# A prologue with raw tiles in SBUF, chunk 0 in three passes, and 18 extra products on TensorE

### What is the reference?

```python
def _L0_conv_ref(x, Wt, bt, Wd, bd):      # x (8, 192, 64, 64), LATENT = 96, N = 4096
    t = jnp.einsum('bchw,oc->bohw', x, Wt) + bt[None, :, None, None]
    Q, V, K = t[:, :LATENT], t[:, LATENT:2 * LATENT], t[:, 2 * LATENT:]
    Qf, Vf, Kf = (a.reshape(B, LATENT, N) for a in (Q, V, K))
    score = jnp.einsum('bcq,bck->bqk', Qf, Kf) / RDK
    index = jax.nn.softmax(score, axis=1)                  # over the queries q
    out = jnp.einsum('bcq,bqk->bck', Vf, index).reshape(B, LATENT, H, W)
    return jnp.einsum('bchw,oc->bohw', out, Wd) + bd[None, :, None, None] + x
```

### What was edited?

The statistics are three columns instead of seven, so that q, k and v share one bound. Fourteen projection tiles come before the statistics on TensorE instead of eleven. Of them and the later ones, 18 are copied to SBUF unscaled ("raw", in the place of x chunks that are used up) and split from there. The two constant rows of q come by DMA. Tiles are cut into pieces between the first maximum products. Chunk 0 is three passes of 8, 12 and 12 query tiles, and its remaining 52 maxima are spread evenly over 14 pairs. Only k5, k6 and k7 are made behind the first scores. GpSimd's low part of x waits for VectorE's. Products of ones are run, 12 ahead of the first tile and 6 inside it.

```diff
+    WARM = 12
+    WARM_BETWEEN = 6
-    FIRST_QB = 2
-    PASSES = [(0, 0, KT * FIRST_QB), (0, KT * FIRST_QB, QT)] + [(c, 0, QT) for c in range(1, CHUNKS)]
+    FIRST_QBS = (0, 2, 5, CHUNKS)
+    FIRST = len(FIRST_QBS) - 1
+    PASSES = [(0, KT * a, KT * b) for a, b in zip(FIRST_QBS, FIRST_QBS[1:])] + [(c, 0, QT) for c in range(1, CHUNKS)]
...
+    RAW = [(name[0], int(name[1:])) for name in "v0 v1 q2 v2 q3 v3 q4 v4 q5 v5 k1 k2 q6 v6 q7 v7 k3 k4".split()]
+    RAW_BANK = "m0 m1 a0 m0 a1 m1 a0 m0 a1 m1 a0 a1 a0 a1 a0 a1 a0 a1".split()
...
+    Y_AT = {(0, 2): ("v", 2), (0, 6): ("v", 3),
+            (1, 1): ("v", 4), (1, 5): ("v", 5), (1, 9): ("v", 6),
+            (2, 1): ("v", 7),
+            (3, 6): ("k", 5), (3, 11): ("k", 6), (3, 16): ("k", 7)}
...
+    RAW_HI_AT = {(0, 0): ("q", 5), (0, 2): ("q", 6), (0, 4): ("q", 7), (0, 6): ("k", 1), (2, 3): ("k", 2),
+                 (2, 8): ("k", 3), (3, 2): ("k", 4)}
+    RAW_COPY_AT = {(1, 0): ("q", 5), (1, 2): ("q", 6), (1, 4): ("q", 7), (1, 7): ("k", 1), (2, 4): ("k", 2),
+                   (2, 9): ("k", 3), (3, 3): ("k", 4)}
...
+    early = [(p, n) for p in range(1, FIRST) for n in range(BASE[p + 1] - BASE[p])] + [(FIRST, n) for n in range(MAXES)]
+    early = early[EARLY_MAXES:]
+    early_pairs = [(p, r) for p in range(FIRST) for r in range(0, BASE[p + 1] - BASE[p], 2)][:-AHEAD]
+    for i, (p, r) in enumerate(early_pairs):
+        MAX_AT[p][r] = early[i * len(early) // len(early_pairs):(i + 1) * len(early) // len(early_pairs)]
...
@@ sync
+                if j == 4:
+                    sp.wait_ge(row_const_set, 1)
+                    rows = q_hi[L:LS, :].rearrange("r (j n) -> r j n", n=CHUNK)
+                    sp.dma_start(rows, row_const[:, :].unsqueeze(1).broadcast_to([2, CHUNKS, CHUNK]))\
+                        .then_inc(q_rows_in, 16)
@@ gpsimd
             for j in range(CHUNKS):
                 pool.wait_ge(x_hi_done, 2 * j + 1)
-                if j == 0:
-                    pool.wait_ge(x_ones_set, 1)
+                if j >= 1:
+                    pool.wait_ge(xb_lo_done, j + 1)
                 nc.gpsimd.tensor_tensor(x_lo[:, j, 0, :], x_stage[:, j, 0, :], x_hi[:, j, 0, :], ALU.subtract)\
...
-            nc.gpsimd.memset(q_hi[L:LS, :], 2.0 ** ROW_LOG).then_inc(columns_set, 1)
...
+            copied_v_lo(0)
+
+            pool.wait_ge(max_rows_done, 2)
+            for i in range(2, 5):
+                copy_lo("q", i)
+            copied_v_lo(1)
+            for g in range(4):
+                pool_lo(g)
...
@@ tensor
+            def multiply_ones(count):
+                for _ in range(count):
+                    nc.tensor.matmul(y_bank[:, 0:P], ones[:, :], ones[:, :], start=True, stop=True)
...
+            pe.wait_ge(columns_set, 1)
+            multiply_ones(WARM)
+            for kind, i in (("k", 0), ("q", 0), ("v", 0), ("q", 1), ("v", 1), ("q", 2), ("v", 2), ("q", 3), ("v", 3),
+                            ("q", 4), ("v", 4), ("q", 5), ("v", 5), ("k", 1)):
+                make_tile(kind, i)
+            turn_stats()
+            make_tile("k", 2)
+            spread_stats()
+            make_tile("q", 6)
             make_tile("v", 6)
...
             max_product(0, 0)
             max_product(0, 1)
+            make_tile("q", 7, 0, 2)
+            max_product(0, 2)
+            make_tile("q", 7, 2, 4)
+            max_product(0, 3)
+            make_tile("q", 7, 4, 5)
             turn_v(0)
...
@@ scalar
-            for part in range(2):
-                split_x(0, part)
-            for j in range(1, CHUNKS):
+            for j in range(CHUNKS):
                 for part in range(2):
                     split_x(j, part)
-                if j >= 2:
-                    v_to_sbuf(j - 2)
...
+                if j >= 3:
+                    raw_to_sbuf(*RAW[j - 3])
+            for kind, i in RAW[CHUNKS - 3:RAW.index(("q", 6))]:
+                raw_to_sbuf(kind, i)
             act.wait_ge(scale_step, HALVES_KNOWN)
+            nc.scalar.reg_load(half_scale, to_half[0:1, 0:1].bitcast(I32))
             tile_hi("k", 0)
             tile_hi("q", 0)
+            raw_to_sbuf("q", 6)
             tile_hi("q", 1)
-            tile_hi("q", 2)
+            raw_to_sbuf("v", 6)
+            raw_hi("q", 2)
+            raw_hi("q", 3)
             turned_v_hi(0)
...
@@ vector
             x_all_maximum()
-            xb_lo(CHUNKS - 1)
             find_scales()
+            for n in range(4):
+                take_max(0, n)
             held_lo("k", 0)
-            take_max(0, 0)
-            take_max(0, 1)
-            held_lo("q", 0)
-            for n in range(2, KT * FIRST_QB):
+            for n in range(4, KT * FIRST_QBS[1]):
                 take_max(0, n)
             join_max(0)
             split_max(0)
+            held_lo("q", 0)
             held_lo("q", 1)
```

More of the change, by code:

```diff
@@ L95, in attention_conv_kernel @@
     MAX_AT = [{} for _ in PASSES]
[L96 to L102, removed]
+    early = [(p, n) for p in range(1, FIRST) for n in range(BASE[p + 1] - BASE[p])] + [(FIRST, n) for n in range(MAXES)]
[3 more added lines that the diff above has]
+        MAX_AT[p][r] = early[i * len(early) // len(early_pairs):(i + 1) * len(early) // len(early_pairs)]
+    for p in range(FIRST - 1, LAST_PASS - 1):
         end = BASE[p + 1] - BASE[p]
@@ L106, in attention_conv_kernel @@
             MAX_AT[at[0]][at[1]] = [(p + 2, 2 * i), (p + 2, 2 * i + 1)]
-    JOIN_AT = [BASE[1] - 1] + [BASE[p + 1] - BASE[p] - 2 * AHEAD - 1 for p in range(1, LAST_PASS)]
+    JOIN_AT = [BASE[p + 1] - BASE[p] - 2 * AHEAD - 1 for p in range(LAST_PASS)]
     def maxima_at(p, r):
         due = MAX_AT[p].get(r - r % 2, ())
-        if p == 0:
-            return (due[0:1], due[1:2], due[4:5]) if r % 2 == 0 else (due[2:3], due[3:4], due[5:])
-        return due[r % 2:r % 2 + 1], (), due[2:] if r % 2 else ()
+        return due[r % 2:r % 2 + 1], due[2 + r % 2:3] if r % 2 == 0 else due[3:]
     POOL_LO = list(range(BASE[1]))
-    POOL_BEHIND = {("k", 2): [0], ("k", 3): [1, 2], ("k", 4): [3, 4], ("v", 2): [5, 6]}
     TURN_AT = [QT - 8] * LAST_PASS + [6]
@@ L155, in attention_conv_kernel @@
         stat_max = sb("stat_max", [P, 1])
[L156 to L160, removed]
+        stat_diag = sb("stat_diag", [P, 3])
+        stat_all = sb("stat_all", [P, 3])
+        bound = sb("bound", [P, 1])
+        inverse_bound = sb("inverse_bound", [P, 1])
+        to_half = sb("to_half", [P, 1])
+        v_to_half = sb("v_to_half", [P, 1])
         v_power = sb("v_power", [P, 1])
@@ L361, in _ @@
                     sp.dma_start(ident[:, :], identity).then_inc(ident_in, 16)
+                if j == 4:
[3 more added lines that the diff above has]
+                        .then_inc(q_rows_in, 16)
             sp.dma_start(wd_in[:, :], wd).then_inc(wd_landed, 16)
             sp.wait_ge(tile_hi_done, 1)
-            sp.dma_start(k_hi[0:L, pass_cols(1)], k_hi[0:L, pass_cols(0)]).then_inc(keys_again, 16)
+            for p in range(1, FIRST):
+                sp.dma_start(k_hi[0:L, pass_cols(p)], k_hi[0:L, pass_cols(0)]).then_inc(keys_again, 16)
             move_max_rows(0)
             load_x_res(0)
-            move_max_rows(1)
+            for p in range(1, FIRST):
+                move_max_rows(p)
             for c in range(CHUNKS):
                 if c + 1 < CHUNKS:
-                    move_max_rows(c + 2)
+                    move_max_rows(c + FIRST)
                 if c >= 1:
@@ L415, in copied_v_lo @@
                                         ALU.subtract).then_inc(v_lo_done, 1)
[L417 to L422, removed]
             def pool_lo(g):
@@ L427, in pool_lo @@
                                         ALU.subtract).then_inc(pool_lo_done, 1)
[L429 to L454, removed]
@@ L455, in _, with first_parts @@
-            copied_v_lo(CHUNKS - 1)
+            def first_parts(p):
+                for half in range(2):
+                    pool.wait_ge(acc_out[half], p + 1)
+                nc.gpsimd.tensor_tensor(acc_first[:, p, :, 0:L], acc_first[:, p, :, 0:L], acc_first[:, p, :, L + 1:V2],
+                                        ALU.add).then_inc(first_joined, 1)
+            copied_v_lo(0)
+            pool.wait_ge(max_rows_done, 2)
+            for i in range(2, 5):
+                copy_lo("q", i)
@@ new lines, in _ @@
+            copied_v_lo(1)
+            for g in range(4):
+                pool_lo(g)
+            copied_v_lo(2)
+            for g in range(4, 8):
+                pool_lo(g)
+            copied_v_lo(3)
+            first_parts(0)
+            copy_lo("q", 5)
+            copied_v_lo(4)
+            copy_lo("q", 6)
+            copy_lo("q", 7)
+            copied_v_lo(5)
+            copy_lo("k", 1)
+            copied_v_lo(6)
+            pool.wait_ge(wd_landed, 16)
+            pool.wait_ge(scale_step, V_POWER_KNOWN)
@@ new lines, in _ @@
+            nc.gpsimd.tensor_tensor(wd_in[0:L, :], wd_in[0:L, :], v_power[0:L, :].broadcast_to([L, C]), ALU.mult)\
```

(125 more changed lines are left out.)

268 lines of the change are left out of this document (112 added, 156 removed).

### What does the profiler show before the change?

One profiled execution on the slowest core, in us unless ns is written; L12 is line 12 of the kernel. 1 busy time (PEld: TensorE's weight loads), 2 busy tenths in 40 slices (PEclk: granted clock), 3 DMA queues, 4 the chain that ended last, 5 costly groups with the idle time before them and its releaser, 6 DMA issues.

```text
span 434.3 us, 10474 instructions; the slowest of 8 cores (432.5 to 434.3 us)
## 1 busy us (share of the span) xinstructions
PE 410.5 (95%) x3324; PEld 268.6 (62%) x3324; DVE 368.6 (85%) x626; ACT 317.0 (73%) x608; POOL 64.9 (15%) x66
## 2 busy tenths in 40 slices
PE   3778898999999999999999999999999999999995
PEld 1444355665666666666666666666666666666664
DVE  4986786998888999899988998899889998976655
ACT  4738657787887677776877687767777777778893
POOL 5555664112310000000100010001000000000000
PEclk9896999999999999999999999999999999999999
DMA  7700100000000020001100020001000200011201
GB/s 189 240 3 9 37 2 2 2 0 2 2 2 2 0 62 15 2 2 37 38 2 2 20 57 0 2 20 57 2 2 0 76 2 2 2 38 39 72 2 38
DMA packets 9314, 11.75 MB, mean 27 GB/s; under 512 B 3340, under 2 KB 4334, under 8 KB 9262
## 3 DMA queue, kind: packets, MB, share of 16 engines
q1 hardware_dynamic: 9074, 10.89, 9.1%
q10 hardware_dynamic: 188, 0.19, 0.2%
HBM read 7.81 MB, written 3.15 MB: 25 GB/s over the span
## 4 chain that ended last, share of the span: by engine, by line
PE 82%; DVE 8%; issue 4%; DMA 2%; ACT 1%; SPq 1%; DVEq 0%; ACTq 0%
PE acc_bank L615 28%; PE s_bank L590 12%; PE s_bank L578 12%; PE m_bank L496 12%; PE s_bank L579 12%; DVE part_max L906 4%; DVE x_part_max L928 2%; DMA x_stage<-x_parts 2%; PE y_bank L663 1%; PE y_bank L665 1%; PE y_bank L664 1%; PE y_bank L651 1%; DVE p_lo L1025 1%; DVE x_lo L952 1%; DMA k_hi<-max_rows 0%
## 5 line engine op out<-in xcount | busy, mean ns | idle before, releaser
L815 ACT ACTIVATE p_hi<-s_bank 128x512 f16<-128x512 f32 x255 | 151.5, 594 | 87.3 <-PE s_bank L590 87.0
L1025 DVE TENSOR_TENSOR p_lo<-s_bank,p_hi 128x512 f16<-128x512 f32 x247 | 169.3, 685 | 36.8 <-ACT s_bank L823 35.4
L906 DVE TENSOR_REDUCE part_max<-m_bank 128x1 f32<-128x512 f32 x256 | 172.9, 680 | 13.6 <-PE m_bank L496 12.7
L823 ACT ACTIVATE s_bank<-s_bank 128x512 f32<-128x512 f32 x247 | 147.4, 597 | 0.0
L615 PE MATMUL acc_bank<-v_ops,p_hi 128*128 128x193 f16 x1024 | 145.7, 246 | 0.0
L615 PE MATMUL acc_bank<-v_ops,p_lo 128*128 128x97 f16 x1024 | 139.9, 207 | 0.2 <-DVE p_lo L1025 0.2
L615 PEld LDWEIGHTS acc_bank<-v_ops,p_lo 128*128 128x128 f16 x1024 | 98.8, 97 | 16.1 <-issue 4.8
L615 PEld LDWEIGHTS acc_bank<-v_ops,p_hi 128*128 128x128 f16 x1024 | 100.0, 98 | 13.0 <-issue 0.7
L496 PE MATMUL m_bank<-q_hi,k_hi 96*128 96x512 f16 x256 | 97.9, 385 | 5.3 <-DVE part_max L906 2.8
L590 PE MATMUL s_bank<-k_hi,q_hi 98*128 98x512 f16 x255 | 97.0, 380 | 1.3 <-DMA k_hi<-max_rows 1.3
L578 PE MATMUL s_bank<-k_lo,q_hi 96*128 96x512 f16 x255 | 96.7, 379 | 0.0
(11 more groups left out here) (161 smaller groups left out, 270.2 us busy)
## 6 DMA issues: line engine op xcount, KB each, us to landing
x_stage<-x_parts SPq DMA_DIRECT2D x16, 256.0 KB, 7.4
y_sb<-x SPq DMA_DIRECT2D x8, 384.0 KB, 3.6
y<-y_sb SPq DMA_DIRECT2D x14, 192.0 KB, 2.1
y<-y_sb SPq DMA_DIRECT2D x4, 96.0 KB, 1.9
k_hi<-max_rows SPq DMA_DIRECT2D x18, 1.0 KB, 2.0
w_in<-w_parts ACTq DMA_DIRECT2D x1, 144.0 KB, 3.0
w_in<-w_parts SPq DMA_DIRECT2D x1, 144.0 KB, 3.1
k_hi<-k_hi SPq DMA_DIRECT2D x1, 96.0 KB, 2.1
```

Of the source, the lines that this page charges most:

```text
L815: nc.scalar.activation(p_hi[:, g % P_RING, :], s, ACT.Exp, bias=P_SHIFT, scale=exp_scale)
L823: nc.scalar.activation(full, s, ACT.Exp, bias=P_SHIFT, scale=exp_scale).then_inc(p_done, 1)
L906: nc.vector.tensor_reduce(part_max[:, kt, qb:qb + 1], m_bank[number % M_RING][:, :], axis=AX.X, op=ALU.max).then_inc(max_taken, 1)
L1025: nc.vector.tensor_tensor(p_lo[:, g % P_RING, :], s_bank[g % S_RING][:, :], p_hi[:, g % P_RING, :], ALU.subtract).then_inc(p_lo_done, 1)
```

### What were the times without the change?

| what | value |
|---|---|
| median of 3 runs | 436.17 us |
| the profiled execution's own time | 435.96 us |
| its span, slowest core | 434.3 us |
| spans of the 8 cores | 432.5 to 434.3 us |
| mean granted TensorE clock of the cores | 0.985 to 0.996 |
| TensorE products, busy | 410.5 us (95%), 3324 instructions |
| VectorE busy | 368.6 us (85%) |
| ScalarE busy | 317.0 us (73%) |
| GpSimd busy | 64.9 us (15%) |
| share of the chain of waits on TensorE | 82% |
| share of it on VectorE | 8% |

### Faster or slower?

The edit saved 1.3% of the run time.

| | before | after |
|---|---|---|
| median | 436.05 us (435.69 to 437.1, 4 runs) | 430.55 us (429.52 to 431.92, 4 runs) |
| ratio, 95% interval | | 0.9872 [0.9839, 0.9904] |
| profiled execution, its span | 435.96 us, 434.3 us | 430.56 us, 429.0 us |

The change takes 5.5 us away. The forecast was 428.0 us (423.5 to 432.5), so the direction and the range held, and the gain was 2.6 us smaller than forecast. Four executions in which the cores of a die showed a much lower granted clock (454.55 and 504.61 us for the kernel before, 473.07 us with the memset put back, 503.35 us for the kernel before with products of ones) are left out of the ratios.

A forecast was written before the change was run, and what follows sets the result against it. TensorE, with VectorE also full, was taken as never idle for long after about 75 us, so only prologue and chunk 0 losses could fall: 436.2 - 9.3 (5.8 + 3.5) + 1.2 = 428.1 us; predicted 428.0, range 423.5 to 432.5.

The forecast's parts named there:

- this mark at 41.5 us: End of the prologue: first scores near 41.5 us instead of 47.3, a gain of 5.8 us.
- The scale chain: Prologue: memset becomes a DMA, fewer small VectorE operations; first maximum product at 30 to 31 us instead of 34.06.
- From the first maximum to the first scores: Prologue stretch: VectorE takes 12 maxima plus splits, about 10.5 us, against 13 before.
- most of what the low clock cost to come back: Prologue, 33 to 36 us at granted clock 0.50: tiles k2, q6, v6 fill the gap before it; no separate size.
- I take 1.2 us for that: Chunk 0 behind the first scores: 1.2 us given back for VectorE's balanced passes 1 and 2 and nearly full ScalarE.
- 3.5 us for projection tiles: Behind the first scores: three projection tiles fewer, at 1.18 us of TensorE each, save 3.5 us.
- 3.7 maxima and two low parts of the exponentials: Passes 1 and 2 of chunk 0: this VectorE work per pair equals TensorE's work, as from 86 to 92 us before.
- the prologue's low clock: Prologue, 33 to 36 us: granted clock 0.50, the 1.2 GHz level, after TensorE worked 1.50 of 3 us.
- ScalarE nearly full: Chunk 0: ScalarE, which had slack, gets raw splits and copies; counted within the 1.2 us given back.
- strongest way to a slower kernel: Pass 0: raw tiles crowd ScalarE and GpSimd, TensorE idles, 1.2 GHz some 10 us more; 438 us; slower 0.04.

### Why was the prediction right in direction, and what it missed?

**The main cause.** The kernel takes 430.55 instead of 436.05 us because its scores start earlier. TensorE's first score product comes at 41.5 instead of 47.3 us on the slowest core. That is 5.8 us, against 5.3 us at the end of the span and 5.5 us in the measured time. The forecast had this mark at 41.5 us, so this term was right. Two parts make it up; the marks in them are means over the cores.

- *The scale chain.* This is the chain of short operations from the last maximum of x to the first scaled tile. The forecast said that taking the 3.51 us GpSimd memset away would bring the first maximum product to 30 or 31 us. It came at 31.05 us, against 33.3 before. With the memset alone put back it was at 33.3 us again, and the kernel took 432.76 instead of 430.55 us. So nothing is gained at this mark while the memset is there. On one core the small VectorE multiplication took 2.46 us beside it, and 0.23 us without it. Once it is gone, the 18 products of ones count too: without them the mark was at 31.8 us and the kernel took 431.45 us.
- *From the first maximum to the first scores.* Here 13.1 us became 10.4 us. The forecast gave this stretch 10.5 us, as VectorE's pace, and expected most of what the low clock cost to come back. When the kernel before got extra products in its gaps, so that the granted clock stayed at 1.00 from 34 to 47 us instead of 0.79 to 0.89, this stretch shortened by 0.9 us, the scores came 1.5 us earlier and the kernel took 435.16 us. The clock is thus a part, and not the main one. The stretch also has four projection tiles in it instead of five, and a new order of VectorE's work. How the other 1.8 us divide between them was not tried apart.

**The step that was mis-sized: "I take 1.2 us for that".** The forecast counted 3.5 us for projection tiles that are no longer made behind the first scores (four fewer in chunk 0, 4.7 us, and one more behind it), and gave back 1.2 us because VectorE and ScalarE would be fuller there. By the slowest core's marks 4.0 us were given back (5.8 + 3.5 - 5.3). From first scores to the end of chunk 0 it took 64.8 us before and 64.2 us after, so that of 4.7 us of removed TensorE work 0.6 us showed.

The forecast named the right place. It held that 3.7 maxima and two low parts of the exponentials for each pair of query tiles are as much work for VectorE as TensorE has, and took this from a stretch of the kernel before in which both were busy for all of 6 us. But there the old placement has 3.2 maxima a pair (32 in ten pairs). At 3.7 a pair the balance is lost: in the second pass of chunk 0 a pair took 4.0 us, VectorE was busy for 22.8 of 23.8 us and TensorE idle for 2.1. With three passes and 3.2 maxima a pair it took 3.3 us, and TensorE was idle for 0.5. The old placement can do this because it puts 20 of the 52 later maxima into the first three pairs, where GpSimd makes the low parts in VectorE's place.

The runs divide the 4.1 us of the 4.7 that did not show on the slowest core:

- 1.7 us went to a low clock in the first pass (below).
- 1.4 us went to the even spread: cores that kept their clock needed 62.5 us from first scores to the end of chunk 0, and with the same three passes and only the maxima placed as before every core needed 61.1 to 61.2 us. That kernel kept its clock too, so the even spread had a part in both of these losses.
- 0.3 us went to the third pass: with two passes as well it was 60.8 us. That kernel took 428.37 us, 2.2 us less than the change. That this is next to the forecast of 428.0 us is chance, as the forecast was for three passes and the even spread.
- 0.7 us are left open (60.8 us, where 64.8 less 4.7 would be 60.1).

With VectorE reading half of the columns of these maxima it was 58.6 us and the kernel took 426.02 us, so VectorE sets the pace here.

**A low clock in a new place.** The forecast expected the prologue's low clock to go, and it went. Part of it came back at about 53 to 56 us. When the last maximum of a pass is taken, VectorE splits the maxima into rows by small operations. The second pass needs only 12 maxima now, so this split comes early in the first pass, beside GpSimd's work. VectorE's timeline after, slowest core:

```profile
49.65 0.74 DVE L995 TENSOR_SCALAR max_rows<-neg_max 128x4 f16<-128x4 f32 x1 [0.17 <-DVE neg_max L987]
50.51 0.99 DVE L998 SCALAR_TENSOR_TENSOR max_rows<-neg_max,max_rows 128x4 f16<-128x4 f32 x1
```

GpSimd's timeline beside it:

```profile
49.48 0.89 POOL L451 TENSOR_TENSOR v_ops<-v_copied,v_ops 128x384 f16<-128x384 f32 x1
50.33 2.26 POOL L457 TENSOR_TENSOR p_lo<-x_stage,p_hi 128x512 f16<-128x512 f32 x2
```

TensorE's timeline, right behind it:

```profile
52.25 0.38 PE L540 MATMUL m_bank<-q_hi,k_hi 96*128 96x512 f16 x1 [1.74 <-DVE part_max L982]
```

The two small operations take 0.17 and 0.16 us where GpSimd is quiet (at 38 us). Here they take 0.74 and 0.99 us. The first ends at 50.39 us, 0.02 us after GpSimd's instruction, and the second at 51.50 us, 0.02 us after the first of GpSimd's next two (1.15 us each, from 50.33 us). So they are held as the multiplication was held by the memset. TensorE waits 1.74 us, and then the granted clock falls. On 5 of the 8 cores it was 0.86 from 48 to 60 us, and they needed 64.1 to 64.2 us from first scores to the end of chunk 0. The 3 cores that kept 1.00 needed 62.5 us. This costs 1.7 us on the slowest core.

In five kernels with three passes the length of this wait and the number of cores whose clock fell go together: 1.82 to 1.83 us without the ones (7 of 8 cores fell), 1.74 to 1.76 us in the kernel after (5), 1.59 to 1.60 us with the memset back (none) and 1.14 to 1.15 us with the maxima placed as before, where only one of the two operations was held (none). With half of the columns it was 0.53 to 0.54 us (none). These are five profiled executions, one of each kernel. By keeping its clock the kernel with the memset back made up part of its 2.3 us delay. With two passes the split came at 57 us, its operations took 0.17 and 0.16 us, and no clock fell.

**ScalarE and GpSimd.** The forecast called ScalarE nearly full and counted it among the losses. Its strongest way to a slower kernel was ScalarE and GpSimd crowding the first pass, with TensorE idle there and at the 1.2 GHz level for 10 us. With only VectorE's reading halved the kernel took 4.5 us less, so ScalarE was not what TensorE mainly waited for. GpSimd did have a hand in it, by another way than forecast: not because its own results came late, but because it held two small VectorE operations. The low clock that followed is a small form of what the forecast described, 1.7 us.

### What carries over to other kernels?

Work taken off the busiest engine shortens a stage only until the next engine sets its pace. So before moving it, ask how much work of that next engine falls on each step of the stage, and put its movable work where it has the least else to do: an even spread is not the balanced one when the engines' other work is uneven. A stretch in which two engines are both full says nothing of what happens with more of one engine's work in it. In a prologue, follow the short operations of the chain that ends last and look at what runs beside them. Here one 3.51 us GpSimd memset was worth 2.3 us at the first scores and 2.2 us between the median times (1.3 us between the profiled executions, where the clock fell in one kernel and not in the other).

### What did the runs show of the hardware?

- A VectorE operation on 128x3 elements, 0.23 us alone, took 1.02 and 2.46 us beside a GpSimd memset of 2x4096 elements, and on both cores it ended 0.02 us after the memset did (29.48 and 29.46 us on one, 29.06 and 29.04 us on the other). In the kernel before, 1.69 us long on 128x7 elements, it ended 0.03 us after it (30.22 and 30.19 us). The Trainium skill, "SBUF — State Buffer", section "SBUF: two separate sides", says that VectorE in some forms and GpSimd take a shared pair of ports as an exclusive lock for a whole instruction, and that the other blocks; the trace agrees (29.48 against 29.46 us).
- The granted clock read 1.00 while the first products of the kernel without ones were 0.43 us apart until 13.8 us and 0.23 us apart soon after it. The distance between products shows a slow start that this column does not. The Trainium skill, "TensorE: Matmul & The Clock Gate", section "Wait — 56ns, not 53.3ns?", gives 426.7 ns from start to start for 512 columns at 1.2 GHz; the 0.43 us agree with it.
- With the same program and nearly the same wait of TensorE (1.74 to 1.76 us), 5 cores fell to the 1.2 GHz level at about 53 to 56 us and 3 did not. The fall was worth 1.7 us. Which core falls was not explained by anything looked at here.
